# First attention: 12 transposes of weights a batch instead of 16, and the values of four batches from three products

**Trace summary.** The page is one execution under the profiler, slowest core; times in us unless marked ns, Lnnn a source line. Parts: engine busy times, 40 slices in busy tenths (PEclk is TensorE's granted clock), DMA queues, the critical chain, the costliest instruction groups (busy, mean ns, idle before and its releaser), DMA issues.

```text
span 1107.3 us, 25056 instructions
## 1 busy us (share of the span) xinstructions
PE 997.0 (90%) x7952; PEld 764.7 (69%) x7952; DVE 621.9 (56%) x1398; ACT 515.6 (47%) x1073; POOL 569.5 (51%) x705
## 2 busy tenths in 40 slices
PE   6899999999999997199999995799999998897993
PEld 5677777777777776099999994456666665465862
DVE  4557676767576764322222222899999985742223
ACT  2555555555555553044444442356666665322630
POOL 0222253334435253545555555788888753375656
PEclk9999999999999998599999997699999999998997
DMA  9711122221112121311111111011111101012524
GB/s 321 261 46 46 46 64 65 67 77 54 54 54 62 47 65 56 103 38 48 47 47 47 47 41 39 24 35 48 47 47 42 39 25 44 13 51 71 145 63 122
DMA packets 99328, 73.61 MB, mean 66 GB/s; under 512 B 8464, under 2 KB 92688, under 8 KB 99024
## 3 DMA queue, kind: packets, MB, share of 16 engines
q1 hardware_dynamic: 93136, 60.39, 17.9%
q0 software_dynamic: 6144, 12.60, 4.1%
HBM read 30.49 MB, written 38.27 MB: 62 GB/s over the span
## 4 chain that ended last, share of the span: by engine, by line
PE 69%; DVE 11%; POOL 8%; issue 5%; ACT 4%; DMA 2%; DVEq 1%; SPq 0%; POOLq 0%; ACTq 0%
PE ps L1630 14%; PE ps L1643 7%; PE ps L1434 6%; PE ps L1715 5%; PE ps L1451 5%; PE ps L1462 5%; PE ps L1471 4%; PE ps L1497 4%; PE ps L1439 3%; POOL xrows L467 3%; PE ps L1721 3%; POOL ew L629 3%; PE ps L1703 2%; ACT pT L765 2%; PE ps L1622 1%
## 5 line engine op out<-in xcount | busy, mean ns | idle before, releaser
L421 POOL TENSOR_TENSOR sc<-sc,rinv 128x616 f32<-128x616 f32 x64 | 76.5, 1216 | 222.6 <-DVE rinv L996 222.6
L1224 DVE TENSOR_TENSOR kbd<-ps,qT 128x512 f32<-128x512 f32 (+1 forms) x96 | 60.0, 625 | 209.0 <-PE ps L1630 202.4
L1630 PE MATMUL ps<-qT,rows_all 128*128 128x128 f32 x1344 | 171.8, 280 | 2.3 <-ACT qT L724 1.7
L1630 PEld LDWEIGHTS ps<-qT,rows_all 128*128 128x128 f32 x1344 | 161.1, 195 | 7.6 <-ACT qT L724 6.5
L479 POOL COPY rows_all<-ew 128x1024 f32 (+1 forms) x120 | 93.0, 786 | 111.1 <-PE ps L1630 105.1
L664 ACT COPY pT<-ps 77x512 f32<-77x512 f32 x128 | 71.4, 582 | 116.6 <-PE ps L1462 116.6
L1643 PE MATMUL ps<-rows_all,kbd 128*128 128x128 f32 x672 | 91.3, 276 | 0.1
L765 ACT COPY pT<-ps 77x512 f32<-77x512 f32 x128 | 71.0, 578 | 42.8 <-PE ps L1715 41.9
L531 POOL TENSOR_TENSOR sc<-sc,rinv 128x616 f32<-128x616 f32 x64 | 76.9, 1222 | 24.7 <-DVE rinv L1292 24.6
L1471 PEld LDWEIGHTS ps<-pT,vv 77*64 77x64 f32 x1024 | 54.2, 137 | 47.6 <-issue 25.3
L1643 PEld LDWEIGHTS ps<-rows_all,kbd 128*128 128x128 f32 x672 | 83.0, 193 | 0.5 <-DVE kbd L1224 0.3
(11 more groups left out here) (211 smaller groups left out, 1935.1 us busy)
## 6 DMA issues: line engine op xcount, KB each, us to landing
yrows<-zeros SPq DMA_DIRECT2D x16, 1088.0 KB, 5.6
ew<-in_ew SPq DMA_DIRECT2D x1, 6144.0 KB, 19.2
sc<-xrows SPq DMA_DIRECT2D x72, 64.0 KB, 1.8
yrows<-sc SPq DMA_DIRECT2D x72, 64.0 KB, 1.5
rows_all<-xf SPq DMA_DIRECT2D x32, 128.0 KB
ew<-in_late SPq DMA_DIRECT2D x15, 256.0 KB, 3.0
xrows<-zeros SPq DMA_DIRECT2D x1, 3072.0 KB, 16.1
sc<-xrows SPq DMA_DIRECT2D x12, 256.0 KB, 2.8
```

The source lines that it names most:

```text
L421: nc.gpsimd.tensor_tensor(p, p, rinv[:, s, k * HALF_HEADS:(k + 1) * HALF_HEADS].unsqueeze(2) .broadcast_to([P, HALF_HEADS, SK]), ALU.mult) ...
L1630: mm = nc.tensor.matmul(ps[:, bank, o:o + P], step_in[:, s, at:at + P], xgT[:, s, k * P:(k + 1) * P], start=True, stop=True)
```

**Old kernel.**

| | before |
|---|---|
| median of 3 runs | 1113.3 us (1112.33 to 1120.63) |
| profiled execution, its own time | 1109.19 us |
| its span | 1107.3 us |
| TensorE busy | 997.0 us, 90% |
| VectorE busy | 621.9 us, 56% |
| ScalarE busy | 515.6 us, 47% |
| GpSimd busy | 569.5 us, 51% |
| 300 to 400 us (first attention), TensorE busy | 99.36 us of 100 |
| 300 to 400 us, VectorE, ScalarE, GpSimd busy | 67.47, 55.27, 40.12 us |

**Task.**

```python
qh = (q @ Wq + bq).reshape(b, -1, N_HEAD, D_K)      # x: (32, 128, 128), normalised
kh = (k @ Wk + bk).reshape(b, -1, N_HEAD, D_K)      # ctx: (32, 77, 128)
vh = (v @ Wv + bv).reshape(b, -1, N_HEAD, D_V)
scores = jnp.einsum('bqhd,bkhd->bhqk', qh, kh) / scale
attn = jax.nn.softmax(scores, axis=-1)
out = jnp.einsum('bhqk,bkhd->bqhd', attn, vh).reshape(b, n_q, N_HEAD * D_V)
x = x + out @ Wo + bo
```

**Change tried.** The 77 keys of the fourth batch, and of the fourth group of four heads, are cut into pieces of 32, 32 and 13, and put into partitions 96 to 127 of the three others. GpSimd writes the normalised weights into a new tile, `packed` (12 blocks of 128 columns: a head's 77, zeros, and from column 96 a piece of one of heads 12 to 15), of which there is one, not two; it lays out the contexts in `value_keys` in the same way. TensorE turns 12 blocks a batch and makes three products (each in two halves) for the values of four batches. ScalarE copies the 77 partitions, and in a further copy the piece, to its place in `pT[:, 3]` and in a third slot of `vv`. An even pair makes the third chunk of values of its own four batches, an odd pair the first two of the next four.

```diff
+            def copy_value_keys(g):
+                nc.gpsimd.tensor_copy(value_keys[:, :, 0:SK], ctxT[:, 4 * g * SK:(4 * g + 3) * SK].rearrange("p (b k) -> p b k", k=SK))
+                nc.gpsimd.tensor_copy(value_keys[:, :, 96:P], ctxT[:, (4 * g + 3) * SK:(4 * g + 3) * SK + 96].rearrange("p (c k) -> p c k", k=32)
+                                      ).then_inc(value_keys_ready, 1)
...
             def normalise(b, s):
                 pool.wait_ge(rinv_done, b + 1)
+                if b:
+                    pool.wait_ge(t_ready, 3 * b)
...
+                nc.gpsimd.tensor_tensor(packed[:, :, 96:P].rearrange("p (c g) k -> p c g k", c=3), split,
+                                        rinv[:, s, WHOLE:NH].unsqueeze(1).unsqueeze(3).broadcast_to([P, 3, 4, 32]), ALU.mult)
                 for k in range(2):
...
+                    lo, hi = k * WHOLE // 2, (k + 1) * WHOLE // 2
+                    nc.gpsimd.tensor_tensor(packed[:, lo:hi, 0:SK], sc[:, s, lo * SK:hi * SK].rearrange("p (h k) -> p h k", k=SK),
+                                            rinv[:, s, lo:hi].unsqueeze(2).broadcast_to([P, WHOLE // 2, SK]), ALU.mult).then_inc(p_done, 1)
...
-                pool.wait_ge(v_ready, 4 * i + 4)
+                pool.wait_ge(k_ready, 6 * i + 6)
                 copy_contexts(i + 1)
+                if i % 2:
+                    pool.wait_ge(v_ready, 6 * (i // 2) + 6)
+                    copy_value_keys(i // 2 + 1)
...
             def move_pT(b, g):
-                act.wait_ge(t_ready, 4 * b + g + 1)
+                act.wait_ge(t_ready, 3 * b + g + 1)
                 nc.scalar.copy(pT[:, g, :], ps[0:SK, TB + g % 2, :]).then_inc(pt_done, 1)
+                n = min(32, SK - 32 * g)
+                nc.scalar.copy(pT[32 * g:32 * g + n, 3, :], ps[96:96 + n, TB + g % 2, :]).then_inc(pt_done, 1)
...
+            def move_v_piece(g, c, n):
+                if c == 0 and past(g, 1):
+                    act.wait_ge(ot_ready, 8 * g)
+                m = min(32, SK - 32 * c)
+                nc.scalar.copy(vv[32 * c:32 * c + m, 2, n * 512:(n + 1) * 512], ps[96:96 + m, VALUE_BANKS[c % 2][n], :]).then_inc(v_done, 1)
...
                 move_pT(b0, 2)
                 move_oT(b0, 0)
-                move_pT(b0, 3)
                 move_oT(b0, 1)
...
                 if not last:
-                    move_v(b0 + 2, 0, (0,))
+                    move_v(*chunk, 0)
                 move_pT(b1, 2)
                 move_oT(b1, 0)
-                move_pT(b1, 3)
                 if not last:
                     exponentials(b0 + 2, 0)
                 move_oT(b1, 1)
                 if not last:
-                    move_v(b0 + 2, 0, (1,))
-                    move_v(b1 + 2, 1)
+                    move_rest_of_v(*chunk, first=1)
+                    if odd:
+                        move_rest_of_v(g + 1, 1)
...
-            def value_half(s, n, bank_free):
+            def value_half(c, n, bank_free):
                 pe.wait_ge(*bank_free)
-                nc.tensor.matmul(ps[0:SK, VALUE_BANKS[s][n], :], cpair[:, s * SK:(s + 1) * SK], wv0[:, n * 512:(n + 1) * 512],
+                nc.tensor.matmul(ps[:, VALUE_BANKS[c % 2][n], :], value_keys[:, c, :], wv0[:, n * 512:(n + 1) * 512],
...
                 for k in range(4):
-                    h = 4 * g + k
-                    mm = nc.tensor.transpose(ps[0:SK, TB + g % 2, k * P:(k + 1) * P], sc[:, s, h * SK:(h + 1) * SK], ident[:, :])
+                    mm = nc.tensor.transpose(ps[:, TB + g % 2, k * P:(k + 1) * P], packed[:, 4 * g + k, :], ident[:, :])
                 mm.then_inc(t_ready, 1)
...
                 weigh_values(b, s, 0)
                 transpose_probs(b, s, 2)
                 weigh_values(b, s, 1)
-                transpose_probs(b, s, 3)
...
-                attend_middle(b1, 1)
+                attend_middle(b1, v1)
                 if not last:
-                    value_half(0, 1, (pt_done, 4 * b1 + 3))
+                    value_half(c, 1, (pt_done, 6 * b1 + 6))
-                attend_end(b1, 1)
-                if not last:
-                    value_half(1, 0, (pt_done, 4 * b1 + 4))
+                attend_end(b1, v1)
+                if not last and odd:
+                    value_half(1, 0, (pt_done, 6 * b1 + 4))
                     value_half(1, 1, (ot_done, 2 * b1 + 1))
```

More of the change, by code:

```diff
@@ L38 @@
 HALF_HEADS = NH // 2
+WHOLE = 12
 EPS = 1e-5
@@ L159, in build @@
         x_res = sb("x_res", [P, NB, D])
-        ctxT = sb("ctxT", [P, NB * SK])
+        ctxT = sb("ctxT", [P, NB * SK + 32])
+        value_keys = sb("value_keys", [P, 3, P])
         ident = sb("ident", [P, P])
@@ L179, in build @@
         qk_w = qT[:, :, :].rearrange("p c q -> p (c q)")
-        vv = sb("vv", [SK, 2, C0 * P])
-        sc = sb("sc", [P, 2, NH * SK])
+        vv = sb("vv", [SK, 3, C0 * P])
+        sc_slots = sb("sc", [P, 2, NH * SK + 32])
+        sc = sc_slots[:, :, 0:NH * SK]
+        packed = sb("packed", [P, WHOLE, P])
         smax = sb("smax", [P, 2, NH])
@@ L243, in build @@
         yrows1 = nc.dram_tensor("yrows1", (L1.tiles * P, D), F32, kind="Internal").ap()
-        r_scratch = sc[:, :, :].rearrange("p s n -> p (s n)")
+        r_scratch = sc_slots[:, :, :].rearrange("p s n -> p (s n)")
         xg = r_scratch[:, 0:TURN * D].rearrange("p (t d) -> p t d", d=D)
@@ L258, in build @@
         ld = {k: sem("ld_" + k) for k in ("x0", "x", "ctx", "id", "wq", "wk", "wv", "wo", "gw")}
-        cp_ready = sem("cpair_ready")
+        cp_ready, value_keys_ready = sem("cpair_ready"), sem("value_keys_ready")
         half_set, var_ready, rstd_ready = sem("half_set"), sem("var_ready"), sem("rstd_ready")
@@ L302, in _ @@
             sp.dma_start(bk0[:, :], a["bk0"]).then_inc(ld["wk"], 16)
-            sp.dma_start(ctxT[:, :], a["ctxT"]).then_inc(ld["ctx"], 16)
+            sp.dma_start(ctxT[:, 0:NB * SK], a["ctxT"]).then_inc(ld["ctx"], 16)
             sp.dma_start(wv0, a["wv0"]).then_inc(ld["wv"], 16)
@@ L414, in copy_contexts @@
                 nc.gpsimd.tensor_copy(cpair[:, :], ctxT[:, bass.ds(i * 2 * SK, 2 * SK)]).then_inc(cp_ready, 1)
+            def copy_value_keys(g):
+                nc.gpsimd.tensor_copy(value_keys[:, :, 0:SK], ctxT[:, 4 * g * SK:(4 * g + 3) * SK].rearrange("p (b k) -> p b k", k=SK))
+                nc.gpsimd.tensor_copy(value_keys[:, :, 96:P], ctxT[:, (4 * g + 3) * SK:(4 * g + 3) * SK + 96].rearrange("p (c k) -> p c k", k=32)
+                                      ).then_inc(value_keys_ready, 1)
             def normalise(b, s):
                 pool.wait_ge(rinv_done, b + 1)
+                if b:
+                    pool.wait_ge(t_ready, 3 * b)
+                split = bass.AP(sc_slots[:, s, WHOLE * SK:].tensor, sc_slots[:, s, WHOLE * SK:].offset,
+                                [list(sc_slots[:, s, :].ap[0]), [32, 3], [SK, 4], [1, 32]])
+                nc.gpsimd.tensor_tensor(packed[:, :, 96:P].rearrange("p (c g) k -> p c g k", c=3), split,
+                                        rinv[:, s, WHOLE:NH].unsqueeze(1).unsqueeze(3).broadcast_to([P, 3, 4, 32]), ALU.mult)
                 for k in range(2):
-                    p = sc[:, s, k * HALF_HEADS * SK:(k + 1) * HALF_HEADS * SK].rearrange("p (h k) -> p h k", h=HALF_HEADS)
-                    nc.gpsimd.tensor_tensor(p, p, rinv[:, s, k * HALF_HEADS:(k + 1) * HALF_HEADS].unsqueeze(2)
-                                            .broadcast_to([P, HALF_HEADS, SK]), ALU.mult).then_inc(p_done, 1)
+                    lo, hi = k * WHOLE // 2, (k + 1) * WHOLE // 2
+                    nc.gpsimd.tensor_tensor(packed[:, lo:hi, 0:SK], sc[:, s, lo * SK:hi * SK].rearrange("p (h k) -> p h k", k=SK),
+                                            rinv[:, s, lo:hi].unsqueeze(2).broadcast_to([P, WHOLE // 2, SK]), ALU.mult).then_inc(p_done, 1)
             def root(turn, n, var, done):
@@ L439, in _ @@
             copy_contexts(0)
+            nc.gpsimd.memset(ctxT[:, NB * SK:], 0.0).then_inc(zeros_set, 1)
+            nc.gpsimd.memset(value_keys[:, :, :], 0.0).then_inc(zeros_set, 1)
+            pool.wait_ge(zeros_set, 3)
+            copy_value_keys(0)
+            nc.gpsimd.memset(packed[:, :, :], 0.0).then_inc(zeros_set, 1)
+            nc.gpsimd.memset(sc_slots[:, :, NH * SK:], 0.0).then_inc(zeros_set, 1)
+            pool.wait_ge(zeros_set, 5)
             normalise(0, 0)
@@ L652, in move_k, with move_v, move_rest_of_v @@
                     last.then_inc(k_done_act, 1)
[L654 to L660, removed]
+            def move_v(g, c, n):
+                if past(g, 1) or c == 2:
+                    act.wait_ge(ot_ready, 8 * g + 2 * c - 2)
+                act.wait_ge(v_ready, 6 * g + 2 * c + n + 1)
+                nc.scalar.copy(vv[:, c % 2, n * 512:(n + 1) * 512], ps[0:SK, VALUE_BANKS[c % 2][n], :]).then_inc(v_done, 1)
+            def move_v_piece(g, c, n):
[3 more added lines that the diff above has]
```

(83 more changed lines are left out.)

**Predicted.** TensorE was taken to set the first attention's pace, with a second chain nearly as long. Net 0.4 + 0.1 = 0.5 us in four batches, 4 us in all, against 1113.3; predicted 1114 us, range 1096 to 1130.

**Outcome.** Run time went up by 2.0%.

The changed kernel took 1136.73 us (median of 4 runs, 1129.51 to 1144.15), the kernel before 1114.67 us beside it: a ratio of 1.0204, 95% interval 1.0140 to 1.0268. It is slower, by about 22 us, and its fastest run is above the slowest of the kernel before. The profiled execution of after took 1136.76 us (span 1134.7 us).

The account below looks back on a forecast made before the run.

Parts of the forecast that it names:

- TensorE's saving becomes waiting: First attention: fewer transposes and value products save TensorE at most 3.8 us in four batches, 30 us over eight groups.
- a second chain nearly as long: First attention: waits from the exponential through VectorE to the next turning of rows, 11.5 us; the engine waits about 0.1 us.
- The exponential starts 0.4 us later, the value product waits 1.1 us: Second batch: eight ScalarE copies before the exponential end 0.4 us later; the product into bank 3 stalls 1.1 us.
- The even pair gains nothing and is 0.4 us longer: Even pair: removed 1.8 and 0.49 us become waiting, since the untouched 11.5 us chain starts 0.4 us later.
- GpSimd's single packed buffer and the split weights: Normalising of weights on GpSimd: might delay the transposes too and make the kernel end slower; no size given.
- The wider transposes: TensorE's transposes in the first attention: left unpriced in the forecast of 1114 us.
- The odd pair loses 0.1 us: Odd pair: two groups of transposes save 0.98 us, the stall costs 1.1 us; 0.1 us enters the net.

**Why the prediction was wrong.**

The prediction was 1114 us, no change; the kernel took 1136.7, against 1114.7 before. The main cause of the 22 us: the pieces that the change cuts have to be copied and normalised apart, by ScalarE (twelve copies more in four batches, each at the price of a full one) and GpSimd (a third instruction a batch). Both stand in the chain that releases TensorE. With the copies of pieces cut to 16 columns (and the rest of their places zero), and every wait and its order kept, the kernel took 1110.9 us instead of 1136.7, against 1114.1 before. An idle of TensorE that comes of these copies was in places followed by a fall of its clock, which made about half of the loss (11.6 of 21.5 us over the 14 pairs measured in the profiled execution).

- **"TensorE's saving becomes waiting": right.** It was put at up to 3.8 us in four batches, to be lost to a second chain nearly as long. With almost free copies four batches, an even and an odd pair, took 25.24 + 25.68 = 50.92 us instead of 25.67 + 25.71 = 51.38: 0.46 us came back.
- **"The exponential starts 0.4 us later, the value product waits 1.1 us": right.** Measured: 0.46 us and 1.12 us.
- **"The even pair gains nothing and is 0.4 us longer": right in size (0.42 us), not in its path.** The prediction took the chain from the exponential over VectorE to the turning of rows. The chain measured went from the sums into GpSimd's three instructions, 0.83 + 1.85 = 2.68 us, all of which the second group of transposes needs; before, the first of two, 1.22 us, sufficed for both first groups. With the third instruction left out and the value product moved behind the weighings, even pairs took 25.82 us and the turning of rows waited up to 0.5 us for VectorE, which is the predicted path. The prediction named GpSimd's single packed buffer and the split weights as a risk and priced neither: it is the split that costs, while GpSimd waited for the sums and not for the buffer. The wider transposes, also unpriced, cost nothing: eight in a row took 1.04 us before (at 304.42) and after (at 264.91).
- **"The odd pair loses 0.1 us": wrong, 0.93 us.** The sum set the stall of 1.1 us against 0.98 us of removed transposes and left out the rest. Between the first transposes of the second batch and the next turning the pair took 16.79 us instead of 16.05: besides the idle, the value product behind it took 1.05 us to the next start instead of 0.95, the step from projection to transposes 2.04 instead of 1.79, and the last scores, which no longer follow transposes, 0.72 instead of 0.62. Nor is the idle alone to blame: with the value product moved behind the weighings the idle was 0.5 us, and odd pairs still took 26.53 us, held by the chain over GpSimd; with GpSimd's third instruction left out as well they took 25.60, a little less than the 25.71 before.
- **What the sum had no term for: the clock.** An idle of 1.1 us was priced at 1.1 us. In the profiled execution the granted clock fell behind some of these, to the lower level for several microseconds, and four of 14 pairs became 11.6 us longer together, more than half of the 21.5 us lost there. Behind one such idle 16 weighings of the values took 1.98 us at a granted clock of 0.50, where behind another they took 1.09. With the value product moved behind the last two weighings, the granted clock was 1.00 over the stage and the kernel took 1126.7 us instead of 1136.7.

The result is thus two steps that add up: 9.9 us from pairs that are steadily longer, of which the prediction had 4, and 11.6 us from the clock, of which it had nothing. Shown is that either of two reliefs, each with part of the work left out, brings the time back: almost free copies alone, or the product moved and GpSimd's third instruction dropped together (1115.4 us against 1112.8 before, with all copies of ScalarE in place). The split between clock and chain rests on one profiled execution of each kernel.

The Trainium skill (ScalarE: Activation LUTs, section "What ACT_TABLE_LOAD costs") gives for an activation with immediate scale and bias, measured on tiles of 128 partitions, 186 ns and 0.833 ns for each column. For ScalarE's copies the trace agrees on the columns, (580 - 165) ns over 496 of them being 0.84 ns each; the fixed part of these copies is smaller, 165 - 16 x 0.84 = 152 ns. On partitions the runs say more than the formula: 13 cost what 77 do.

**What to carry to other kernels.**

Packing more into a TensorE instruction is paid where its output is unpacked: a copy of 13 partitions took 578 ns, one of 77 took 582, so three pieces cost as much as three full groups, and here four groups became six copies. Where a page shows TensorE 99% busy and a second chain within a tenth of a microsecond of it, look through that chain first, engine by engine, since work taken from TensorE only turns into waiting there. And a new idle on TensorE has to be priced with what the clock does behind it, not at its own length.

**What the runs showed of the hardware.**

The clock. In the kernel after, idles of 1.12 us ahead of the value products at 131.31 and at 296.22 us stand in the same program a few pairs apart; behind the first the same 16 weighings took 1.98 us at a granted clock of 0.50, behind the second 1.09. In the kernel with only the values packed, which has one wait of 1.4 us in every even pair and none ahead of the value products, the clock fell behind two of seven. In the kernel with the product moved, single waits of up to 1.2 us at the projection were left, and the granted clock was 1.00 over 30 to 430 us. So the length of one idle doesn't decide it, and these runs don't show what does.
